# Edge weights times gathered rows: four multiplies a batch in place of two

**Trace summary.** The page is one execution under the profiler, slowest core; times in us unless marked ns, Lnnn a source line. Parts: engine busy times, 40 slices in busy tenths (PEclk is TensorE's granted clock), DMA queues, the critical chain, the costliest instruction groups (busy, mean ns, idle before and its releaser), DMA issues.

```text
span 5874.0 us, 108259 instructions
## 1 busy us (share of the span) xinstructions
PE 3301.3 (56%) x17082; PEld 2856.3 (49%) x17082; DVE 2936.5 (50%) x7981; ACT 881.9 (15%) x2352; POOL 4378.2 (75%) x4593
## 2 busy tenths in 40 slices
PE   7788888888888534444444444443444433444343
PEld 5666667666666534434344443433343433434333
DVE  5555555555555444445444444544444445544444
ACT  2333333333333100000000000010000000000000
POOL 7777777777777577777777777767777777777775
PEclk9788777887777666666666666666666666666666
DMA  2222222222322222222222222222222222222222
GB/s 74 65 65 66 65 66 65 66 65 66 72 65 66 56 49 54 54 54 54 54 56 57 54 54 54 54 54 44 54 56 58 54 54 53 54 56 54 54 54 54
DMA packets 315227, 340.99 MB, mean 58 GB/s; under 512 B 215882, under 2 KB 218287, under 8 KB 314431
## 3 DMA queue, kind: packets, MB, share of 16 engines
q0 software_dynamic: 146720, 225.66, 18.3%
q1 hardware_dynamic: 156064, 106.31, 6.3%
q10 hardware_dynamic: 11648, 2.26, 0.2%
HBM read 288.28 MB, written 45.56 MB: 57 GB/s over the span
## 4 chain that ended last, share of the span: by engine, by line
POOL 73%; issue 24%; PE 2%; DVE 1%; DMA 0%; ACT 0%; POOLq 0%; SPq 0%; DVEq 0%; ACTq 0%
POOL b_ring L1163 73%; PE b_ps L1209 1%; PE b_ps L1190 0%; DVE b_ring L1600 0%; PE b_ps L1183 0%; PE b_ps L1244 0%; PE b_ps L1232 0%; DMA b_ring<-x_rows,b_src_idx 0%; DMA b_agg<-b_agg_tab 0%; DMA b_ring<-b_m_tab,b_src_idx 0%; PE b_ps L1222 0%; DMA b_m_tab<-b_m_sb 0%; DVE b_bn L1517 0%; PE b_ps L1240 0%; PE b_ps L1227 0%
## 5 line engine op out<-in xcount | busy, mean ns | idle before, releaser
L1163 POOL DMA_INDIRECT b_ring<-b_m_tab,b_src_idx x3048 | 2889.6, 948 | 990.0 <-issue 929.1
L1600 DVE SCALAR_TENSOR_TENSOR b_ring<-b_ring,b_keep_b 128x96 f32<-128x96 f32 x4353 | 1395.0, 320 | 1093.6 <-DMA b_ring<-b_m_tab,b_src_idx 869.5
L1163 POOL DMA_INDIRECT b_ring<-x_rows,b_src_idx x1537 | 1487.6, 968 | 470.2 <-issue 468.3
L1209 PE MATMUL b_ps<-b_ring,b_hot 128*128 128x96 f32 x9378 | 1786.2, 378 | 55.6 <-DVE b_rows_out L1500 51.8
L1209 PEld LDWEIGHTS b_ps<-b_ring,b_hot 128*128 128x128 f32 x9378 | 1751.5, 292 | 89.0 <-DVE b_rows_out L1500 82.3
L1222 PE MATMUL b_ps<-b_held_in,b_hot_head 128*128 128x96 f32 x672 | 205.2, 399 | 1198.3 <-ACT b_held_in L1383 1184.5
L1277 PE MATMUL b_ps<-b_ident,b_ring 128*96 128x128 f32 x336 | 138.3, 412 | 1158.6 <-DVE b_ring L1600 1158.4
L1222 PEld LDWEIGHTS b_ps<-b_held_in,b_hot_head 128*128 128x128 f32 x672 | 136.2, 253 | 1271.6 <-ACT b_held_in L1383 1269.9
L1475 DVE TENSOR_TENSOR b_hot<-b_ps,b_end_rel 128x1792 f32<-128x1792 f32 x336 | 679.0, 2021 | 0.0
L1277 PEld LDWEIGHTS b_ps<-b_ident,b_ring 128*96 128x96 f32 x336 | 62.8, 187 | 1194.3 <-DVE b_ring L1600 1169.0
L1190 PEld LDWEIGHTS b_ps<-b_w2a_sb,b_hT 97*128 97x128 f32 x3126 | 508.7, 238 | 205.5 <-ACT b_hT L1363 102.7
(11 more groups left out here) (82 smaller groups left out, 1661.9 us busy)
## 6 DMA issues: line engine op xcount, KB each, us to landing
b_ring<-b_m_tab ACTq DMA_DIRECT2D x4992, 0.4 KB
b_ring<-b_m_tab SPq DMA_DIRECT2D x4992, 0.4 KB
b_ring<-b_m_tab,b_src_idx POOLq DMA_INDIRECT x3048, 2.5
b_ring<-x_rows SPq DMA_DIRECT2D x2496, 0.4 KB
b_ring<-x_rows,b_src_idx POOLq DMA_INDIRECT x1537, 2.5
b_agg_tab<-b_rows_out SPq DMA_DIRECT2D x336, 48.0 KB
b_ea_sb<-b_ea SPq DMA_DIRECT2D x112, 136.0 KB
b_ring<-x_rows ACTq DMA_DIRECT2D x832, 0.4 KB
```

Of the source, the lines that this page charges most:

```text
L1163: pool.indirect_dma_start(ring[:, s, g, :], None, table, bass.IndirectOffsetOnAxis(src_idx[:, b * BG + g:b * BG + g + 1], 0)).then_inc(gat ...
L1209: mm = nc.tensor.matmul(ps_agg[:, 0:D], hot[:, q, g, :], ring[:, s, g, :], start=g == 0, stop=g == b_steps(b) - 1)
L1600: v.scalar_tensor_tensor(ring[:, s, g, :], ring[:, s, g - 1, :], keep_b[:, q, g:g + 1], ring[:, s, g, :], ALU.mult, merge).then_inc(step_d ...
```

**Starting point.**

- time, median of 3 runs: 5877.51 us (5873.99 to 5878.01)
- the profiled execution, time and span: 5875.8 us, 5874.0 us
- busy share of the span: PE, DVE, ACT, POOL: 56%, 50%, 15%, 75%
- chain that ended last, by engine: POOL 73%, issue 24%, PE 2%, DVE 1%

**Computes.**

```python
def gnn(x, src, dst, edge_attr, W1, b1, W2, b2, Ws, bs, Wn, bn):
    h = relu(edge_attr @ W1.T + b1)
    w = h @ W2.T + b2
    msg = w * x[src]                        # the product that is changed
    agg = segment_sum(msg, dst, N)
    return relu(x @ Ws.T + bs + agg @ Wn.T + bn)

def sage_pool(x, src, dst, Wp, bp, Ws, Wn, b):
    m = relu(x @ Wp + bp)
    agg = segment_max(m[src], dst, N)       # 0 where a node has no edge
    return x @ Ws + agg @ Wn + b

x = layernorm(x + gnn(x, ...))
h = l2norm(relu(sage_pool(x, ...)))         # weights of layer 1
h = l2norm(sage_pool(h, ...))               # weights of layer 2
out = layernorm(x + h)
```

**Patch.** The multiply of weights and rows in phase 0 goes from two pieces a batch (8 and 6 steps) to one for each group of weights (4, 4, 4 and 2 steps). A piece now waits only for its own group of weights, and stands right before the first scan step that needs it. The wait for gathered rows stays in two halves. The counters that follow the multiplies count four to a batch (`B_NG`), also where ACT waits before it overwrites weights. Here `GQ` is 4, `B_PART` 8.

```diff
@@ copy_weights (ACT)
-                    act.wait_ge(msg_done, b * 2 - 2)
+                    act.wait_ge(msg_done, b * B_NG - B_NG)
@@ body (DVE)
                     if g in (0, B_PART):
-                        h, g1 = (0, B_PART) if g == 0 else (1, b_steps(b))
+                        h = 0 if g == 0 else 1
                         dve.wait_ge(gathered[s][h], b_gathers(ph, J, k, b, h))
...
-                        if ph == 0:
-
-                            dve.wait_ge(w_copied, b * B_NG + (-(-g1 // GQ) + 2))
-                            v.tensor_tensor(flat(ring[:, s, g:g1]), w_sb[:, q, g * D:g1 * D],
-                                            flat(ring[:, s, g:g1]), ALU.mult).then_inc(msg_done, 1)
-                            dve.wait_ge(msg_done, b * 2 + (h + 1))
+                    if ph == 0 and g % GQ == 0:
+                        g1 = min(g + GQ, b_steps(b))
+                        dve.wait_ge(w_copied, b * B_NG + (g // GQ + 3))
+                        v.tensor_tensor(flat(ring[:, s, g:g1]), w_sb[:, q, g * D:g1 * D],
+                                        flat(ring[:, s, g:g1]), ALU.mult).then_inc(msg_done, 1)
+                        dve.wait_ge(msg_done, b * B_NG + (g // GQ + 1))
                     if g:
                         dve.wait_ge(step_done, b * per + (ph * B_STEPS + g))
```

**After the run.** The edit hardly moved the run time (-0.23%).

The changed kernel takes 5863.34 us (median of 11 runs, 5861.48 to 5867.44) where the kernel before takes 5877.51 us (11 runs, 5873.99 to 5882.91): 14.2 us less, a ratio of 0.9977 with a 95% interval of 0.997 to 0.9985. The profiled executions differ by 8.4 us (5875.8 and 5867.44 us).

A forecast was written before the change was run, and what follows sets the result against it. The prediction took POOL, issuing gathers, to bound phase 0, with DVE following. It added 0.2 us at the end of phase 0 to 5877.5 us and forecast no change: 5878 us, between 5871 and 5885.

The forecast's parts named there:

- That VectorE's added work costs nothing: DVE in phase 0: four pieces cost 0.38 us more a batch, 43 us in 112 batches, nearly all while awaiting gathers.
- That 0.2 us are added where phase 0 ends: Last batch, before phase 1: one multiply of 0.96 us becomes two of 0.57 us, about 0.2 us more, once.
- That gathers pace phase 0 and keep their duration whatever VectorE does: POOL in phase 0: issuing 1537 gathers bounds it, one every 1.27 us; gather time, 968 ns, enters the sum unchanged.
- a way to a slower end: Phase 0 gathers: 20 ns excess from multiplies grows, by number 31 us (5909 us), by busy time 7 us; slower 4%.
- an earlier first scan step: DVE in phase 0: first scan step moves behind a shorter multiply; gains nothing, as rows are still awaited by halves.

**Why the prediction was wrong.**

It forecast no change, 5878 us between 5871 and 5885, and gave 2% to a faster kernel. The measured time is 5863.34 us, 14.2 us less than before.

**The main cause.** GpSimd's gathers set the pace of phase 0, the pass that weights the rows and sums them. A multiply of two SBUF tensors on VectorE holds up a gather that starts while it runs: the gather ends 0.81 to 0.84 us after that multiply's end, where an unhindered one takes 0.94 us in all. Shorter multiplies have less left to wait for. In the kernel before gathers lost 25.6 and 27.4 us that way in two profiles, in the changed kernel 19.0, 16.1 and 17.9 in three. With the same two long multiplies, but a constant in PSUM as the second factor, no gather was held by them and the mean gather fell from 968 to 948 ns; with a constant in SBUF it was 974 ns and the kernel 27 us slower (both leave the weights out).

**That VectorE's added work costs nothing: right.** The forecast put about 0.38 us more of multiplies on each batch, in time that VectorE would spend waiting for gathers. Busy time of the multiplies rose from 191.9 to 226.2 us, 0.31 us a batch, and with fourteen multiplies a batch to 400.0 us, while the kernel became faster each time.

**That 0.2 us are added where phase 0 ends: right in kind, over-estimated, and too small to matter.** Two short multiplies stand on the chain of waits there in place of one of 0.96 us and add 0.05 us; phase 1 began 9.0 us earlier regardless.

**That gathers pace phase 0 and keep their duration whatever VectorE does: the step that failed.** The first half is right. The sum then held the duration of a gather, 0.968 us, fixed; in the changed kernel it is 0.959 to 0.961 us. The forecast did see that gathers took 20 ns longer in phase 0 than in the later phases, and it named the multiplies as a possible reason, but only as a way to a slower end: it priced the delay by the multiplies' number (31 us more) or by their busy time (7 us more). What a gather loses is the rest of one running multiply, less 0.13 us. A longer one is met more often and leaves more to wait, so a sum over multiplies of a given time goes by the squares of their lengths, and pieces of half the length halve it if the starts fall anywhere: 768² + 576² = 921,600 a batch before, 3 x 384² + 192² = 479,232 after, a factor of 0.52. The time lost behind multiplies, averaged over the profiles, fell from 26.5 to 17.7 us, a factor of 0.67. The starts do not fall just anywhere, since many multiplies are released by a landing gather (94 of 224 in the kernel before); that this makes the difference between the factors was not shown. One multiply of 1344 elements a batch (a factor of 1.96) held gathers for 52.4 us and took 5903.5 us, seven of 192 held 9.5 us and took 5858.6, fourteen of 96 held 0.9 us and took 5844.2, as much as with no multiply (5844.5).

The Trainium skill, "SBUF — State Buffer", section "Who interferes with whom", states that a VectorE instruction with two SBUF inputs contends with a GpSimd instruction that reads SBUF, through a read interface that the two share. The trace agrees: the gather reads its indices from SBUF, and it is held by the multiply of two SBUF tensors and not by the one with a factor in PSUM. That it is the reading of the indices which waits, no run here shows.

**What the size is made of.** The gathers of phase 0 lost 12.6 us less on average over the profiles, 8.8 of that behind multiplies and 4.0 behind scan steps (the segmented scan's instructions, 96 elements each); the profiled times differ by 11.1 us and the medians by 14.2. Why scan steps hold less (7.3 us before, 3.3 after) was not settled: they are the same instructions in both kernels, and only when they run against the gathers differs. The 3 us between profiles and medians lie in the kernel before, whose two profiled executions (5875.8 and 5873.95 us) are under its median; in two further series that median was 5876.1 us, which would make the gain 12.8 us.

**Other explanations.** With the four multiplies issued back to back ahead of the scan steps the kernel took 5863.0 us, so it is not an earlier first scan step. With four multiplies that wait for weights by halves it took 5867.5 us against 5876.1 before, so the finer wait for weights is not what makes most of the gain; the 4 us between this kernel and the changed one are within what the intervals leave open, and its gathers lost 3.5 us more.

**What to carry to other kernels.**

Where GpSimd's indirect DMAs set the pace, look at the duration of single gathers beside what VectorE runs at their start: instructions with two SBUF inputs delay them, even when VectorE has idle time to spare. Cut such instructions short, or let one input come from PSUM (here tried with a constant alone); fourteen short multiplies in place of two long ones cost no more than none and took the kernel from 5876 to 5844 us. An excess in the mean of an engine's instructions (968 against 948 ns) is a term to explain before it is held fixed.

**What the runs showed of the hardware.**

- The hold ends with the instruction and not with a group of them: with two multiplies back to back a held gather went on after the first.
- The longest hold is 0.09, 0.20, 0.39 and 1.37 us behind multiplies of 96, 192, 384 and 1344 elements, about 1 ns an element, though these take 0.26, 0.35, 0.56 and 1.56 us. Of the 0.15 to 0.19 us by which it is shorter, 0.13 lie at the multiply's end: a held gather ends 0.82 us after it, and an unhindered one takes 0.94.
- The rest lies at its start, where the multiply is the one that loses. Wherever a gather went unhindered with 0.16 us or more of a two-SBUF multiply ahead of it (90 times in phase 0, over the traces of all kernels that have such multiplies), it had started within 0.043 us of the multiply's start, and the multiply took 0.03 to 0.08 us longer than usual. With one multiply of 1344 elements a batch, which takes 1.56 us otherwise:

```profile
709.75 1.59 DVE L1595 TENSOR_TENSOR b_ring<-b_w_sb,b_ring 128x1344 f32<-128x1344 f32 x1
709.76 0.94 POOL L1163 DMA_INDIRECT b_ring<-x_rows,b_src_idx  x1 [0.30 <-issue]
```

- Length alone does not hold. The comparison that builds one-hot columns takes 2.02 us on VectorE with one input in PSUM (here in the kernel before, 900 to 1000 us); of 561 gathers that started while it ran there with at least 0.126 us to go none took more than 0.956 us.

```profile
L1475 DVE TENSOR_TENSOR b_hot<-b_ps,b_end_rel 128x1792 f32<-128x1792 f32 x5 | 10.1, 2019 | 0.0
```

- Scan steps of 96 elements, with two SBUF inputs, hold a gather for up to 0.10 us, as multiplies of 96 elements do; in the kernel with fourteen multiplies the two together came to 2.1 us, less than the scan steps' own 5.2 us in the kernel without multiplies. Why was not tried.
